# Causal linear attention in a transformer kernel: head denominators summed directly in the rows that use them, value projection in high and low parts, preparation reordered

### What is the reference?

```python
def _fastmax_causal_p1(q, k, v):                 # all [b, 16, 2048, 64]
    qn = max over tokens of ||q||; kn = the same of ||k||   # per head
    q = q / qn; k = k / kn
    kv = jnp.cumsum(k[..., :, None] * v[..., None, :], axis=2)
    num = jnp.cumsum(v, axis=2) + jnp.einsum('bhnd,bhnde->bhne', q, kv)
    ksum = jnp.cumsum(k, axis=2)
    den = jnp.arange(1, n + 1) + jnp.einsum('bhnd,bhnd->bhn', q, ksum)
    return num / den[..., None]
x = x + heads_joined(_fastmax_causal_p1(q, k, v)) @ Wo.T + bo
```

### What does the change do?

- The denominators are summed by 16 products with 64 columns of ones into banks 4 and 5, so that each of a head's 64 rows holds its own copy. `repeat`, its selection matrix and ScalarE's copy of its result are gone. VectorE adds the count to two tiles of 128x512 and takes one reciprocal of 128x1024.
- In VectorE's stream this comes behind the state update, which it stood ahead of.
- The values' projection, two fp32 products, becomes six fp32r products of high and low parts; the weights are split in the preparation.
- Preparation: queries first, then keys; the folded matrices in another order; the running sum in four pieces, three of them inside the first chunk; w2's low part behind the loop; no clearing of `c_kv`; the sums at the chunk ends go to bank 5, behind the first numerators.

```diff
 # GpSimd
+            pool.wait_ge(c_wvd, 1)
+            pool.tensor_tensor(c_wvr[:, 1], c_wvT..., c_wvr[:, 0].bitcast(F32), ALU.subtract).then_inc(c_wvd, 1)
             pool.wait_ge(c_norm, 3)
...
-            split_low(pool, 2)
-            pool.wait_ge(c_norm, 7)
             for t in range(T):
+                if t % 4 == 0:
+                    pool.wait_ge(c_cumd, t // 4 + 1)
...
+            split_low(pool, 2)
 # ScalarE
-                if n in (12, 18, 31):
-                    split_high(act, (12, 18, 31).index(n))
+                if n == 22:
+                    act.wait_ge(later_load, LATER)
+                    act.activation(c_wvr[:, 0], c_wvT..., ACT.Copy).then_inc(c_wvd, 1)
+                if n in (12, 18):
+                    split_high(act, (12, 18).index(n))
...
-                if t:
-                    act.wait_ge(c_rpm, t)
-                    act.activation(c_rep..., pair[2][:, :, :], ACT.Copy).then_inc(c_rpc, 1)
...
+                if t == T - 1:
+                    split_high(act, 2)
 # VectorE
-            dve.tensor_tensor_scan(c_cum, xnT[:, XO:XO + S], c_zero, 0.0, ALU.add, ALU.add).then_inc(c_norm, 1)
-            dve.wait_ge(g_split, 3)
-            dve.memset(c_kv, 0.0)
+            running_sum(0)
...
             def outputs(t):
-                dve.wait_ge(c_rpc, t + 1)
+                dve.wait_ge(c_rcd, t + 1)
...
                 if t:
                     update(t - 1)
+                else:
+                    for g in range(1, G):
+                        running_sum(g)
...
-                dve.wait_ge(c_dm, t + 1)
-                c(dve.scalar_tensor_tensor(c_den[:, 0], bank[4][:, 0:P], float(P * t), c_cnt, ALU.add, ALU.add))
-                dve.reciprocal(c_den[:, 1], c_den[:, 0]).then_inc(c_rdd, 1)
                 if t < T - 1:
                     for i in range(4):
                         dve.wait_ge(c_kvm, 4 * t + i + 1)
...
+                dve.wait_ge(c_dm, t + 1)
+                for a in range(2):
+                    dve.scalar_tensor_tensor(c_rep[:, a]..., bank[4 + a]..., float(P * t),
+                                             c_cnt.unsqueeze(1).broadcast_to([P, 4, P]), ALU.add, ALU.add
+                                             ).then_inc(c_rdd, 1)
+                dve.wait_ge(c_rdd, 2 * t + 2)
+                dve.reciprocal(c_rep, c_rep).then_inc(c_rcd, 1)
 # TensorE
-                t, side = divmod(n, 2)
+                side, t = divmod(n, T)
...
-            def repeat(t):
+            def sums(t):
...
+                for j in range(NH // 2):
+                    if j % 2 == 0:
+                        pe.wait_ge(c_zd, 4 * t + j // 2 + 1)
+                    for i in range(2):
+                        ins = pe.matmul(bank[4 + j // 4][CD * i:CD * (i + 1), P * (j % 4):P * (j % 4 + 1)],
+                                        c_ones[:, 0:CD], c_z[:, 2 * j + i, :], tile_position=(0, CD * i))
+                ins.then_inc(c_dm, 1)
...
                 for a in range(2):
-                    ins = pe.matmul(pair[2][:, a, :], xnT[:, xtile(t)], c_wvT[:, 8 * a:8 * (a + 1), :])
+                    if t:
+                        pe.wait_ge(c_rdd, 2 * (t - 1) + a + 1)
+                    for q, (v, w) in enumerate(PARTS):
+                        ins = pe.matmul(bank[4 + a], xr[:, v, P * t:P * (t + 1)], c_wvr[:, w, NB * a:NB * (a + 1)],
+                                        start=(q == 0), stop=(q == 2))
...
-                pe.wait_ge(c_zd, 4 * t + 4)
-                for j in range(4):
-                    for i in range(4):
-                        ins = pe.matmul(bank[4][32 * i:32 * (i + 1), 0:P], c_unit[:, j, :], c_z[:, 4 * i + j, :], ...)
-                ins.then_inc(c_dm, 1)
+                if t == 0:
+                    ends_of_chunks()
+                sums(t)
 # the MoE behind the loop
+                            pe.wait_ge(g_split, 3)
```

More of the change, by code:

```diff
@@ L1430, in program @@
         qk_load = sem("qk_load")
-        g_stage = [sem(f"g_stage{i}") for i in range(2)]
+        g_stage = [sem(f"g_stage{i}") for i in range(3)]
         g_split = sem("g_split")
@@ L1446, in later_weights @@
             for j in range(3):
-                if j == 2:
-                    sp.wait_ge(g_split, 1)
                 source = I["G_w13"][:, j].rearrange("p e h -> p (e h)") if j < 2 else I["G_w2"].rearrange("p e a n -> p (e a n)")
-                sp.dma_start(g_raw[:, j % 2, :], source).then_inc(g_stage[j % 2], 16)
+                sp.dma_start(raw_of(j), source).then_inc(g_stage[j], 16)
         LATER = 128
@@ L1464, in program @@
         c_ch = arena.take(NH)
-        c_ones = arena.take(P)
         c_mask = arena.take(P)
-        c_cnt = arena.take(P)
+        arena.at += 2 * P
         c_cnti = arena.take(P, dtype=I32)
         c_cum = arena.take(S)
[L1470 to L1477, removed]
+        c_zero = arena.take(NB)
+        arena.at -= NB
+        c_rep = arena.take(2, NB)
+        g_raw2 = arena.take(NX * GI)
         raw_words = arena.at
@@ L1487, in program @@
         work_words = arena.at
+        arena.at = c_wnat_words + (13 * T + G) * NE + 8 * T + 4 * G * NE + G * P
+        c_vs = arena.take(NH // 2, T)
+        c_ones = arena.take(P)
+        c_cnt = arena.take(P)
         arena.at = raw_words
@@ L1494, in program @@
             c_wr.append(rounded.take(2, NH * CD))
+        rounded.at = 4 * S + 2 * NX * GI
+        c_wvr = rounded.take(2, NH * CD)
         rounded.at = XR_WORDS
@@ L1503, in program @@
         c_norm = sem("c_norm")
+        c_cumd = sem("c_cumd")
+        c_wvd = sem("c_wvd")
+        c_rcd = sem("c_rcd")
         c_am = sem("c_am")
@@ L1521, in program @@
         c_rdd = sem("c_rdd")
-        c_rpm = sem("c_rpm")
-        c_rpc = sem("c_rpc")
         c_out = sem("c_out")
@@ L1527, in program @@
         g_whi = sem("g_whi")
+        raw_of = lambda j: g_raw[:, j] if j < 2 else g_raw2
         def split_high(act, j):
-            act.wait_ge(g_stage[j % 2], 16 * (j // 2 + 1))
-            act.activation(g_w[j], g_raw[:, j % 2, :], ACT.Copy).then_inc(g_whi, 1)
+            act.wait_ge(g_stage[j], 16)
+            act.activation(g_w[j], raw_of(j), ACT.Copy).then_inc(g_whi, 1)
         def split_low(pool, j):
             pool.wait_ge(g_whi, j + 1)
-            pool.tensor_tensor(g_wlo[j], g_raw[:, j % 2, :], g_w[j].bitcast(F32), ALU.subtract).then_inc(g_split, 1)
+            pool.tensor_tensor(g_wlo[j], raw_of(j), g_w[j].bitcast(F32), ALU.subtract).then_inc(g_split, 1)
+        A_ORDER = (2, 3, 0, 1)
         def cla_gpsimd(pool):
@@ L1541, in cla_gpsimd @@
             pool.memset(c_mask, 1.0)
[L1542 to L1546, removed]
             pool.iota(c_cnti, [[1, P]], base=1, channel_multiplier=0).then_inc(c_consts, 1)
@@ L1550, in cla_gpsimd @@
             pool.affine_select(out=c_mask, in_=c_mask, compare_op=ALU.is_ge, fill=0.0, base=0,
-                               pattern=[[1, P]], channel_multiplier=-1)
-            for j in range(4):
-                ins = pool.memset(c_unit[:, j, j:j + 1], 1.0)
-            ins.then_inc(c_consts, 1)
+                               pattern=[[1, P]], channel_multiplier=-1).then_inc(c_consts, 1)
             pool.wait_ge(later_load, LATER)
@@ L1562, in cla_gpsimd @@
                 split_low(pool, j)
+            pool.wait_ge(c_wvd, 1)
+            pool.tensor_tensor(c_wvr[:, 1], c_wvT.rearrange("p h d -> p (h d)"), c_wvr[:, 0].bitcast(F32), ALU.subtract
+                               ).then_inc(c_wvd, 1)
             pool.wait_ge(c_norm, 3)
             pool.tensor_tensor(c_r[0:2 * NH, 1:2], c_r[0:2 * NH, 0:1], mhalf[0:2 * NH, 0:1], ALU.pow).then_inc(c_norm, 1)
-            split_low(pool, 2)
-            pool.wait_ge(c_norm, 7)
             for t in range(T):
+                if t % 4 == 0:
+                    pool.wait_ge(c_cumd, t // 4 + 1)
                 for i in range(4):
@@ L1596, in cla_scalar @@
                                ACT.Square).then_inc(c_sqd, 1)
-                if n in (12, 18, 31):
-                    split_high(act, (12, 18, 31).index(n))
+                if n == 22:
+                    act.wait_ge(later_load, LATER)
+                    act.activation(c_wvr[:, 0], c_wvT.rearrange("p h d -> p (h d)"), ACT.Copy).then_inc(c_wvd, 1)
+                if n in (12, 18):
+                    split_high(act, (12, 18).index(n))
             for t in range(T):
                 if t == 0:
-                    act.wait_ge(g_split, 3)
+                    act.wait_ge(g_split, 2)
                 for i in range(4):
@@ L1609, in cla_scalar @@
                     act.activation(c_ar[:, 0, 4 * i:4 * i + 4, :], src, ACT.Copy).then_inc(c_apc, 1)
-                if t:
-                    act.wait_ge(c_rpm, t)
-                    act.activation(c_rep.rearrange("p (a j) n -> p a (j n)", a=2), pair[2][:, :, :], ACT.Copy
-                                   ).then_inc(c_rpc, 1)
                 act.wait_ge(c_vm, t + 1)
@@ L1625, in cla_scalar @@
```

(82 more changed lines are left out.)

### What does the profiler show before the change?

The page is one execution under the profiler, slowest core; times in us unless marked ns, Lnnn a source line. Parts: engine busy times, 40 slices in busy tenths (PEclk is TensorE's granted clock), DMA queues, the critical chain, the costliest instruction groups (busy, mean ns, idle before and its releaser), DMA issues.

```text
span 1319.8 us, 22554 instructions
## 1 busy us (share of the span) xinstructions
PE 1229.4 (93%) x8536; PEld 871.9 (66%) x8538; DVE 908.6 (69%) x2134; ACT 717.8 (54%) x1091; POOL 522.8 (40%) x538
## 2 busy tenths in 40 slices
PE   7999998999897979799999999899997999999998
PEld 4222222233477678688888888778775899987886
DVE  6788788778657768765657576576664566676665
ACT  4888998988532238333332333455554444465554
POOL 5122156557644236333322333355653000055554
PEclk9899999899998989799999999999998999999999
DMA  3043734000100022000000000131000000112200
GB/s 77 25 75 66 122 69 62 1 2 0 42 1 1 1 90 85 1 1 2 1 2 1 2 2 2 65 129 51 14 1 0 1 1 1 65 46 84 79 2 17
DMA packets 18734, 42.56 MB, mean 32 GB/s; under 512 B 4353, under 2 KB 9697, under 8 KB 17121
## 3 DMA queue, kind: packets, MB, share of 16 engines
q1 hardware_dynamic: 17776, 40.90, 12.2%
q10 hardware_dynamic: 848, 0.21, 0.1%
HBM read 35.20 MB, written 5.90 MB: 31 GB/s over the span
## 4 chain that ended last, share of the span: by engine, by line
PE 72%; DVE 14%; ACT 7%; issue 4%; POOL 3%; POOLq 0%; ACTq 0%; DVEq 0%
PE pair L1993 12%; PE pair L2154 6%; PE pair L711 5%; PE pair L1791 5%; ACT arena L471 4%; PE pair L2360 4%; PE pair L696 4%; PE pair L1825 4%; PE pair L2333 3%; PE pair L1759 3%; PE pair L1867 2%; PE pair L1813 2%; PE pair L1850 2%; PE pair L1855 2%; PE pair L1831 2%
## 5 line engine op out<-in xcount | busy, mean ns | idle before, releaser
L471 ACT ACTIVATE arena<-pair 128x1024 f32<-128x1024 f32 (+3 forms) x320 | 260.8, 928 | 36.7 <-PE pair L696 36.2
L576 DVE TENSOR_SCALAR arena<-arena 128x1024 f32<-128x1024 f32 (+3 forms) x320 | 209.1, 681 | 50.3 <-ACT arena L471 46.7
L1993 PE MATMUL pair<-rounded 128*128 128x512 f32 x864 | 222.1, 393 | 0.0
L2064 POOL TENSOR_TENSOR arena<-arena 128x512 f32<-128x512 f32 x128 | 165.5, 1294 | 129.0 <-ACT arena L2003 128.9
L1993 PEld LDWEIGHTS pair<-rounded 128*128 128x128 f32 x864 | 161.3, 189 | 34.1 <-ACT arena L2003 0.4
L2020 DVE TENSOR_TENSOR pair<-pair,arena 128x512 f32<-128x512 f32 x144 | 100.4, 698 | 93.7 <-POOL arena L2064 89.5
L711 PE MATMUL pair<-arena 128*9 128x512 f32 (+3 forms) x1280 | 152.6, 550 | 10.4 <-DVE arena L576 5.0
L696 PEld LDWEIGHTS pair<-rounded 36*128 36x128 f32 x640 | 53.8, 192 | 137.8 <-ACT arena L471 96.2
L1573 POOL TENSOR_TENSOR arena<-arena 128x512 f32<-128x512 f32 x64 | 80.2, 1288 | 157.8 <-ACT rounded L1609 149.8
L696 PE MATMUL pair<-rounded 36*128 36x512 f32 (+1 forms) x640 | 126.5, 459 | 13.4 <-DVE rounded L565 4.6
L2003 ACT ACTIVATE arena<-pair 128x512 f32<-128x512 f32 x144 | 86.0, 597 | 95.4 <-PE pair L1993 94.7
(11 more groups left out here) (366 smaller groups left out, 2213.1 us busy)
## 6 DMA issues: line engine op xcount, KB each, us to landing
arena<-combine SPq DMA_DIRECT2D x32, 512.0 KB, 5.5
rounded<-split_parts SPq DMA_DIRECT2D x36, 192.0 KB
arena<-in_G_w SPq DMA_DIRECT2D x3, 1152.0 KB, 11.8
split_parts<-rounded SPq DMA_DIRECT2D x8, 384.0 KB, 3.6
split_parts<-rounded SPq DMA_DIRECT2D x8, 192.0 KB, 2.2
x<-in_x SPq DMA_DIRECT2D x4, 256.0 KB, 3.7
arena<-in_C_wqkT SPq DMA_DIRECT2D x1, 1024.0 KB, 4.7
arena<-in_C_wnat SPq DMA_DIRECT2D x1, 1024.0 KB, 4.8
```

Of the source, the lines that this page charges most:

```text
L471: act.activation(pring[:, r % 6, :, c:NB], home[m][:, :, c:NB], ACT.Exp, scale=float(1.0 / np.sqrt(np.float32(DQK)))).then_inc(a_exp, 1)
L576: dve.tensor_scalar(pring[:, r, :, c:NB], pring[:, r, :, c:NB], 1.0 / top, top, ALU.max, ALU.min).then_inc(a_clip, 1)
L1993: ins = pe.matmul(bank[mm % 2] if a == 0 else bank[2 + mm % 4], source[:, GI * e + P * i:GI * e + P * (i + 1)], xr[:, v, NB * b:NB * (b + ...
L2064: pool.tensor_tensor(g_s[:, mm % 3, :], g_s[:, mm % 3, :], weights_of(rep, b)[:, e - 1, :], ALU.mult).then_inc(g_sw, 1)
```

### What were the times without the change?

| what | us |
|---|---|
| median of 3 runs (1319.58 to 1326.6) | 1320.66 |
| the profiled execution, and its span | 1321.54, 1319.8 |
| busy: PE, DVE, ACT, POOL | 1229.4, 908.6, 717.8, 522.8 |
| last product of queries and keys ends; first `project` starts (L1791) | 532.06; 545.47 |
| DVE L1650 (32x32), while POOL L1535 splits w2 (5.02) | 5.00 |
| DVE scan L1662 over 2048 columns | 4.41 |
| one chunk, TensorE: L1806 repeat, L1831 values, L1813 finish | 1.16, 1.88, 1.95 |
| one chunk, TensorE: L1850 and L1855 numerators (32 products), L1862 denominators | 3.6, 1.08 |
| one chunk, DVE: L1689 low parts (4), L1672 outputs (8), L1701 masked scores (4) | 0.69 each, 2.16, 2.48 |
| one chunk, DVE: idle until TensorE's L1862 | 4.3 to 5.1 |
| one chunk, ACT: L1608 and L1609 (4 pairs), L1612 spread reciprocals, L1617 values | 4.0, 1.11, 1.02 |

### Did it help?

Change in run time: +8.0%.

The changed kernel took 1427.9 us (median of 4 runs, 1425.85 to 1431.02) against 1320.58 for the kernel before: ratio 1.0801, 95% interval 1.0778 to 1.0825. It is slower by 107 us.

A forecast was written before the change was run, and what follows sets the result against it. TensorE bounded the loop before, but VectorE's long reciprocal, ahead of the low parts that release the scores, would decide. Sum: 1320.7 + 80 (chunks) + 4 (last chunk) + 10 (clock) - 7 (preparation) = 1408 us, range 1380 to 1438.

The forecast's parts named there:

- Fifteen longer chunks: In the loop: each chunk takes 23.0 us, 5.3 more; fifteen such chunks cost 80 us.
- The clock: After TensorE's idle stretch of some 5.5 us a chunk, granted clock falls behind some gaps: adds 10 us, up to 30.
- the preparation: Ahead of and into the first chunk: VectorE's 5.0 us operation shrinks, scan and clearing leave the way; gives back about 7.
- The price of the reciprocal: VectorE's reciprocal of 1024 columns: 6.3 ns a column, from 252 ns for 16 and 953 for 128, so about 6.6 us.
- The path: In VectorE's stream the reciprocal precedes the next low parts; scores start 9.3 us after the projection's start instead of 4.8.
- The rival that it hides in VectorE's waiting: Reciprocal under 1 us or hidden in VectorE's 4 to 5 us of waiting; kernel ends at 1300 us; faster 0.05.
- The last chunk: End of the loop: adds about 4 us, as its outputs wait for the same reciprocal.
- The two groups of edits: TensorE's chunk work: repeat dropped (1.16 us), values 1.88 to about 1.5, denominators 1.08 to about 1.8; saves about 0.8.

### Why the prediction held, and which terms were off

The kernel was forecast at 1408 us, in a range of 1380 to 1438, and took 1427.9. The main cause is the width of VectorE's reciprocal. The change takes it of 1024 columns a chunk instead of 128, and it costs VectorE by the column: 0.95 us became 6.55. With it left out the kernel took 1313.6 us; with it, 1427.9. TensorE's next scores wait for the low parts that VectorE makes behind it. The loop's 14 chunks between the second and the last projection add up:

| chunks 1 to 14 | us | clock |
|---|---|---|
| kernel before | 251.3 | 1.00 |
| after, without the reciprocal | 243.4 | 1.00 |
| after, idle stretch filled with products | 315.8 | 1.00 |
| after | 341.4 | 0.90 |

The other edits save 7.9 us there, waiting for the reciprocal costs 72.4, and the lower clock behind the wait 25.6. The sum is the 90.1 us measured.

The total came nearer than its terms did, as these erred in both directions. Fifteen longer chunks were forecast at 80 us without the clock. With the idle stretch filled, 14 cost 64.5 us more than before (315.8 - 251.3), 4.6 each, so fifteen cost some 69. The clock was forecast at 10 and cost 25.6 in the 14 chunks alone, and the preparation's 7 us came to 2. Another 7.6 us arose outside the parts that the forecast looked at.

**The price of the reciprocal** was worked out from two smaller ones (252 ns for 16 columns, 953 for 128) as about 6.6 us; it took 6.55. The Trainium skill, page "VectorE: DVE Perf Modes", section "First, the fixed hardware budget", says that a reciprocal is done by an iterative divide with a repeat count. The trace agrees in kind, though it does not show the steps: the reciprocal cost 6.25 ns a column between 128 and 1024 columns, while a count addition of 512 columns took 0.68 us, 1.3 ns a column.

**The path.** The prediction said that the scores would start 9.3 us behind the projection instead of 4.8, as the reciprocal stands ahead of the low parts in VectorE's stream. Measured: 9.0 us. The chunk without any effect of the clock was forecast at 23.0 us; with the idle stretch filled it was 22.4. One thing it left unsaid is that this order alone is not to blame: moved behind the low parts, the same reciprocal held up the outputs instead, and the kernel took 1461.5 us. The numerators may not overwrite their banks before the outputs have read them, and the outputs need the reciprocal, so it lay in the loop at both places tried. The rival that it hides in VectorE's waiting fails on the order of the work: in the chunk shown VectorE waits 5.73 us until 610.86, and the denominators, which the reciprocal needs, are ready only at 610.19 (608.27 + 1.92). An output taken a whole chunk later, with banks of its own, was not tried.

**The clock** was the term that missed most in size. The prediction added 10 us, up to 30, as if the granted clock fell behind some of the gaps. It fell behind every one: the mean of each of the 14 chunks was 0.86 to 0.93, that of all 0.90, and filling the stretch gave back 29 us of the kernel (1427.9 to 1398.4), 25.6 of them in the 14 chunks. The Trainium skill, page "TensorE: Matmul & The Clock Gate", section "What's actually happening", says that "the default state is throttled, and activity releases the throttle". The runs agree: with products of no use in the stretch the scores took 3.05 us at 1.00, without them 4.57 with the clock at 0.50 for part of them.

**The last chunk** was forecast at its share of the loop plus 4 us, because its outputs wait for the same reciprocal. From the last projection to the first update of x behind the loop it is 24.9 us before (814.69 to 839.61) and 36.7 after (905.53 to 942.21), 11.8 more: a chunk's 6.2 and 5.6 on top. The timeline of the kernel after shows the wait:

```profile
929.80 6.55 DVE L1744 RECIPROCAL arena<-arena 128x1024 f32<-128x1024 f32 x1
...
938.68 3.49 PE L1833 MATMUL pair<-arena 128*128 128x128 f32 x16 [5.94 <-DVE arena L1675]
```

**The preparation** was forecast to give back 7 us. From the fifth block's second group of turns to the first projection it did shrink, from 61.5 us (483.97 to 545.47) to 56.5 (486.86 to 543.33), 5.0 less. Up to the 32x32 operation shown below both took 52.8 us, so that operation's 4.8 us are nearly all of it. But the first chunk grew from 17.9 to 20.8 us and took 2.9 of that again. The timeline, before and then after:

```profile
536.72 5.02 POOL L1535 TENSOR_TENSOR rounded<-arena,rounded 128x2304 fp32r<-128x2304 f32 x1
536.77 5.00 DVE L1650 TENSOR_SCALAR arena<-ident,arena 32x32 f32<-32x32 f32 x1 [0.68 <-POOL arena L1564]
```

```profile
539.65 0.23 DVE L1649 TENSOR_SCALAR arena<-ident,arena 32x32 f32<-32x32 f32 x1 [0.67 <-POOL arena L1563]
...
554.11 3.92 DVE L1665 TENSOR_TENSOR_SCAN arena<-xnT,arena 128x512 f32<-128x512 f32 x3
...
558.08 1.96 PE L1798 MATMUL pair<-arena 128*128 128x15 f32 x16 [0.79 <-DVE arena L1665]
560.08 0.28 DVE L1711 COPY arena<-pair 128x120 f32<-128x120 f32 x1 [2.03 <-PE pair L1798]
560.42 1.97 PE L1826 MATMUL pair<-arena 128*64 128x128 f32 x32 [0.38 <-DVE arena L1711]
```

The same 32x32 operation takes 0.23 us without GpSimd's split of w2 beside it. The sums at the chunk ends, though, moved into the first chunk ahead of its denominators: the last pieces of the scan, 16 products and a copy hold these up until 560.42. The prediction counted what left the way to the first low part, not what came back behind it. The net gain was 2 us.

The two groups of edits that the prediction took for small savings of TensorE, no repeat (1.16 us) and cheaper values (1.88 to 1.54) against dearer denominators (1.08 to 1.92), were so: 0.55 us a chunk against some 0.8 forecast (17.72 to 17.17 without the reciprocal, which leaves out before's 0.95 us on VectorE too).

What is left of the 107.3 us between the two profiled spans: 2.9 us lie ahead of that second group of turns and 4.7 behind the first update of x that follows the loop. In one stretch there (1102.6 to 1142.6 us) the granted clock was 0.79, and 0.91 in its counterpart of before. No edit is shown to cause either part. The four variants of the changed kernel have the same code in both, and there the first part took 482.4 to 489.9 us (484.0 before, 486.9 after) and the second 480.9 to 485.0 (480.2 before, 484.9 after). So a few us of such parts differ from one execution to another.

### What carries over to other kernels?

Before a value is copied over more columns to save a step elsewhere, price every operation that will then run on the wide form: the two durations of a narrow and a wider one in the trace give its price per column, and a reciprocal here costs nearly five times as much per column as an addition. In this loop, whose bound engine had no gaps, a long operation on another engine that lies on the loop's own chain of results cost most of its length, 5.2 us a chunk for 6.55, and moving it only moved the wait. Count the clock too: here the 14 waits of 5.3 us cost another 25.6 us through the lower clock, about a third of their length.

### What did the hardware show that was not expected?

- With half of the reciprocal, TensorE stood idle for only 2.08 us a chunk. Behind this stretch the granted clock fell to 0.50 in ten of 14 chunks, and the scores then took 4.60 us instead of 3.05; in the other four it stayed at 1.00.
- Filling idle time of TensorE with products that nobody reads made the changed kernel 29 us faster (1427.9 to 1398.4).
- A 32x32 operation of VectorE took 5.00 us beside GpSimd's subtraction over 2304 columns, and 0.23 us without it; the reciprocal, in contrast, took 6.55 us in every chunk although GpSimd ran a product of 4.9 us beside it.
